# Rescheduling the output stage inside the last head of an attention batch

**Profile.** The page is one execution under the profiler, slowest core; times in us unless marked ns, Lnnn a source line. Parts: engine busy times, 40 slices in busy tenths (PEclk is TensorE's granted clock), DMA queues, the critical chain, the costliest instruction groups (busy, mean ns, idle before and its releaser), DMA issues. The chain is left out here.

```text
span 3876.6 us, 62339 instructions
## 1 busy us (share of the span) xinstructions
PE 3635.1 (94%) x16432; PEld 2880.3 (74%) x16432; DVE 3223.5 (83%) x5438; ACT 2593.5 (67%) x3802; POOL 2665.0 (69%) x1104
## 2 busy tenths in 40 slices
PE   3999999998899999999889999999988999999988
PEld 1788888876578788887657888887765888888866
DVE  6888888887888888888778888888877888888884
ACT  2577777776367777777636777777753777777773
POOL 5677777785367777777446777777735777777772
PEclk8999999998899999999889999999988999999998
DMA  5221222221422221222142222221223222222122
GB/s 217 63 44 41 50 43 43 44 73 66 132 61 45 49 44 41 43 42 79 68 129 47 45 50 45 50 45 39 74 86 105 48 44 50 44 50 43 39 74 76
DMA packets 326332, 239.48 MB, mean 62 GB/s; under 512 B 225616, under 2 KB 250192, under 8 KB 322896
## 3 DMA queue, kind: packets, MB, share of 16 engines
q1 hardware_dynamic: 325968, 235.29, 23.8%
HBM read 86.02 MB, written 56.62 MB: 37 GB/s over the span
## 5 line engine op out<-in xcount | busy, mean ns | idle before, releaser
L437 POOL TENSOR_TENSOR pl<-probs,ph 128x1024 fp32r<-128x1024 f32 x1024 | 2449.5, 2402 | 864.5 <-ACT ph L548 858.2
L686 DVE TENSOR_REDUCE nm<-ps 128x1 f32<-128x512 f32 x2048 | 1387.8, 684 | 331.1 <-PE ps L997 326.8
L544 ACT ACTIVATE probs<-ps 128x512 f32<-128x512 f32 x2048 | 1109.4, 593 | 408.5 <-PE ps L1046 387.1
L548 ACT ACTIVATE ph<-probs 128x1024 fp32r<-128x1024 f32 x1024 | 1085.9, 1060 | 308.4 <-PE ps L1027 302.1
L1026 PE MATMUL ps<-ph,v_hl 128*128 128x512 f32 x2048 | 826.4, 404 | 39.7 <-ACT ot L524 24.2
L1045 PE MATMUL ps<-q_hh,k_hl 128*128 128x512 f32 x2048 | 815.8, 398 | 4.6 <-ACT probs L544 4.4
L1027 PE MATMUL ps<-pl,v_hl 128*128 128x512 f32 x2048 | 811.6, 396 | 0.0
L1046 PE MATMUL ps<-q_lm,k_h 128*128 128x512 f32 x2048 | 811.4, 396 | 0.0
L997 PE MATMUL ps<-k_hl,q_hh 128*128 128x512 f32 x2048 | 700.5, 416 | 51.7 <-DVE nm L686 27.6
L704 DVE TENSOR_TENSOR ps<-ps,probs 128x512 f32<-128x512 f32 x896 | 619.9, 692 | 34.7 <-ACT probs L544 31.7
L708 DVE TENSOR_TENSOR ps<-ps,probs 128x512 f32<-128x512 f32 x896 | 619.5, 691 | 8.6 <-DVE ps L704 0.5
(11 more groups left out here) (102 smaller groups left out, 2733.4 us busy)
## 6 DMA issues: line engine op xcount, KB each, us to landing
q_hh<-rs SPq DMA_DIRECT2D x224, 128.0 KB, 2.4
k_hl<-rs SPq DMA_DIRECT2D x224, 128.0 KB, 2.4
xb<-in_x_dram SPq DMA_DIRECT2D x16, 1024.0 KB, 8.3
w_halves<-w_scratch SPq DMA_DIRECT2D x128, 128.0 KB, 2.6
z_scratch<-xb SPq DMA_DIRECT2D x16, 1024.0 KB, 4.5
vt<-z_scratch SPq DMA_DIRECT2D x64, 256.0 KB, 3.0
out_dram<-vt SPq DMA_DIRECT2D x64, 256.0 KB, 3.2
k_h<-rs SPq DMA_DIRECT2D x112, 128.0 KB, 2.4
```

Source lines behind the costliest of these rows:

```text
L437: nc.gpsimd.tensor_tensor(pl[:, u % 2, :], probs[:, u % 2, :], ph[:, u % 2, :], ALU.subtract).then_inc(pl_ready, 1)
L544: e = nc.scalar.activation(probs[:, u % 2, i * W:(i + 1) * W], ps[:, BANK_S[(2 * u + i + 64 * s) % 3], :], ACT.Exp, scale=SCALE).then_inc( ...
L548: nc.scalar.activation(ph[:, u % 2, :], probs[:, u % 2, :], ACT.Copy).then_inc(ph_ready, 1)
L686: nc.vector.tensor_reduce(nm4[:, q % 2, i, kc:kc + 1], ps[:, BANK_MX[n % 2], :], op=ALU.max, axis=AX.X, negate=True).then_inc(mx_free[n % ...
```

**Timings so far.**

| what | value |
|---|---|
| time, median of 3 (lowest to highest) | 3877.78 us (3872.85 to 3881.66) |
| profiled execution: its own time, its span | 3878.4 us, 3876.6 us |
| mean granted TensorE clock, share of full speed | 0.967 |
| busy share: PE, DVE, ACT, POOL | 94%, 83%, 67%, 69% |
| last head, 3740 to 3750 us: PE, DVE, ACT busy; clock | 7.05, 9.30, 4.62 us; 0.86 |
| last head, 3750 to 3760 us: PE, DVE, ACT busy; clock | 8.84, 7.63, 6.38 us; 0.97 |
| last head, 3770 to 3780 us: PE, DVE, ACT busy; clock | 8.59, 6.23, 9.72 us; 0.83 |
| last head, 3780 to 3790 us: PE, DVE, ACT busy; clock | 7.04, 7.75, 6.96 us; 0.74 |
| normalising group 0 at 3769.30 us, group 1 at 3783.28 us (four operations each) | 1.91 us, 4.00 us |
| one subtraction of GpSimd (`pl`) | 2.40 us |
| exponentials of units 27 and 28 start at | 3792.76 us, 3797.18 us |

**Task.**

```python
x = x + conv_ref(group_norm(x))
# conv_ref, with tokens as rows (2048 x 512), 8 heads of 64:
xn  = layernorm(xp, gamma1, beta1)
q, k, v = split(xn @ w_qkv + b_qkv)
attn = softmax(q @ k.T * scale)          # 2048 x 2048 for each head
o = concat_heads(attn @ v)
o = layernorm(o, gamma2, beta2)          # over the 512 channels of a token
o = o @ w_out + b_out + xn
```

**Change tried.** The statistics of group 0 move from units 12 and 13 to unit 20, those of group 1 from units 20 and 21 to unit 21. The square roots are taken after unit 22 in place of 21. Group 0 is normalised in unit 23 in place of 21, group 1 in units 25 and 26 (two operations each) in place of 25 alone. The eight transposes go from units 22 to 29 to units 24 to 31. ScalarE handles a turned output after the exponentials and the copy of the unit, where it did so ahead of them; the eighth one comes after the last unit.

```diff
 LOAD_OB, LOAD_Z = 5, 14
-OUT_STATS = {UPB * t + LAG + 10 + i: (t, i) for t in range(NT - 1) for i in range(2)}
-OUT_STD = 21
 OUT_EARLY = 2
-OUT_NORM = {OUT_STD + NK * t: t for t in range(OUT_EARLY)}
-OUT_TURN = {OUT_STD + 1 + n: divmod(n, NK) for n in range(OUT_EARLY * NK)}
+OUT_STATS = {20: (0, (0, 1)), 21: (1, (0, 1)), 28: (2, (0,)), 29: (2, (1,))}
+OUT_STD = 22
+OUT_NORM = {23: (0, 0, 4), 25: (1, 0, 2), 26: (1, 2, 4)}
+OUT_TURN = {24 + n: divmod(n, NK) for n in range(OUT_EARLY * NK)}
...
                 for slot, u in turn(b, HEADS // 2 - 1, last_pair=True):
+                    unit(slot, u)
                     if not slot.has_next and u - 1 in OUT_TURN:
                         output_hi(b, *OUT_TURN[u - 1])
-                    unit(slot, u)
                     if not slot.has_next:
                         beside_last(b, u)
 
+                output_hi(b, *OUT_TURN[UNITS - 1])
                 take_output(Slot(b + 1, 0, 0), -1)
...
-            def output_norm(b, t):
+            def output_norm(b, t, first=0, end=4):
                 r = rs2[:, 4 * t:4 * t + 4]
-                dve.wait_ge(std2_ready, b * NT + t + 1)
-                nc.vector.reciprocal(r, r).then_inc(inv2_ready, 1)
-                dve.wait_ge(inv2_ready, b * NT + t + 1)
-                for i in range(4 * t, 4 * t + 4):
+                if first == 0:
+                    dve.wait_ge(std2_ready, b * NT + t + 1)
+                    nc.vector.reciprocal(r, r).then_inc(inv2_ready, 1)
+                    dve.wait_ge(inv2_ready, b * NT + t + 1)
+                for i in range(4 * t + first, 4 * t + end):
                     on = nc.vector.tensor_scalar(ob[:, i, :], ob[:, i, :], mv2[:, i, 0:1], rs2[:, i:i + 1],
                                                  ALU.subtract, ALU.mult)
-                on.then_inc(on_ready, 1)
+                if end == 4:
+                    on.then_inc(on_ready, 1)
...
             def beside_last(b, u):
                 if u in OUT_STATS:
-                    output_stats(b, *OUT_STATS[u])
+                    t, halves = OUT_STATS[u]
+                    for half in halves:
+                        output_stats(b, t, half)
                 if u in OUT_NORM:
-                    output_norm(b, OUT_NORM[u])
+                    output_norm(b, *OUT_NORM[u])
                 if u - 1 in OUT_TURN:
                     output_lo(b, *OUT_TURN[u - 1])
...
+                output_lo(b, *OUT_TURN[UNITS - 1])
                 output_norm(b, 2)
```

**Estimate beforehand.** VectorE was taken to set the pace up to unit 19, ScalarE from unit 22. Early 2.5 plus late 4.2 gave 6.7 us a batch, taken as 5.5: 3877.8 - 4 x 5.5 = 3856 us, between 3843 and 3872.

**Outcome.** Change in run time: +0.82%.

| | before | after |
|---|---|---|
| time, median (lowest to highest) | 3876.04 us (3872.85 to 3881.66, 4 runs) | 3908.09 us (3901.73 to 3915.3, 4 runs) |
| ratio to before, 95% interval | | 1.0082 (1.0059 to 1.0104) |
| span of the profiled execution | 3876.6 us | 3913.4 us |
| mean granted TensorE clock | 0.967 | 0.960 |

The change makes the kernel 32 us slower, 8 us a batch. The instruction counts are the same (62339), so the loss comes from waits and from operations that last longer, not from more operations.

What follows compares the result with a forecast made beforehand.

Steps and rivals of the forecast that it cites:

- all eight turned outputs precede the last exponentials: End of each batch's last head: two fewer turned outputs ahead of the last exponentials would save 2.7 us a batch.
- A gain of 4.2 us a batch: Late part of the last head: 2.7 + 4.3 + 0.7 us won less 3.5 us of new waits.
- The wait behind the first normalising: Scores of unit 25 in the last head would wait 1.5 us more a batch behind group 0's normalising.
- A wait of 4.3 us: Normalising two units ahead of the second group's transposes would remove unit 27's 3.04 us wait and some 1.3 us before it.
- The early gain: Moving statistics from units 12 and 13 to units without maxima would free about 2.5 us a batch.
- The wait for the second group's statistics: With eight statistics in two units, ScalarE would wait 2 us more a batch for the second group's.
- GpSimd's backlog at the end: Before the last head's output copy: GpSimd's backlog, part of a 5.31 us wait, would shrink by 0.7 us.
- The way to a slower kernel: Units 23 to 31 at TensorE's lower clock, 4.4 us each, would cost 9 us a batch; slower by over 0.2%: 0.06.

**Why the prediction was wrong.**

**The main cause of the outcome is the order of ScalarE's turned outputs.** The last head of a batch runs in 32 steps (units). The change lets ScalarE handle a transposed block (a turned output) after a unit's exponentials and copy, where it did so before them. TensorE's next transposes wait for ScalarE to have read the one bank that they write, and the next unit's scores stand behind them in TensorE's order, so ScalarE then waits for scores. TensorE's wait before its transposes that a turned output ended grew from 2.2 to 45.9 us over the kernel. With only this order put back, the changed kernel took 3875.28 us in place of 3908.09 us; the old kernel with only this order changed took 3913.31 us in place of 3879.16 us. Both are 8 to 8.5 us a batch, on average about 1 us for each of eight turned outputs.

**The step that failed: "all eight turned outputs precede the last exponentials; after, six do, which takes 2 x 1.33 = 2.7 us off".** The prediction held that from unit 22 on ScalarE sets the pace, counted ScalarE's busy time in front of the last exponentials and took 3.40 us a unit as ScalarE's own limit, which the order could not change. But ScalarE was busy for only 18.1 of the 29.1 us from unit 26 to the end of the head in the old kernel. The prediction didn't ask who waits for a turned output. The diff's tables and the transposes' wait on the previous turned output were enough to see it. In the changed kernel a unit took 4.39 us even at TensorE's upper clock; with the order put back it took 3.40 us. A gain of 4.2 us a batch was forecast for the late half of the head, from unit 18 to its end. The old kernel took 59.7 us for it, the changed one 72.4 us, and with the order put back it was still 62.9 us: from unit 26 to the end it was faster than the old kernel (25.2 against 29.1 us) and from unit 18 to unit 26 slower by more (37.7 against 30.6 us). Whether two turned outputs fewer in front of the last exponentials save 2.7 us was not tested, as with the order put back only one was fewer.

**The wait behind the first normalising was sized too small.** It was put at 1.5 us a batch more than before. For TensorE's own idle time that was right, 4.82 us in place of 3.44 us; but in the old kernel ScalarE did not wait behind it, as it took square roots meanwhile, and in the new place it waited 5.75 us. Beside two subtractions of GpSimd the four operations took 6.10 us in place of 1.91 us, and TensorE's transposes and the next scores stood behind them. With GpSimd held until the normalising was done, it took 1.9 us, and the kernel 3894.87 us in place of 3908.09 us, 3.3 us a batch. The old kernel's trace held the warning: its second normalising, beside one subtraction, took 4.00 us. The prediction took 1.2 us off its sum for that and kept the short wait in it. The Trainium skill, page "SBUF — State Buffer", section "SBUF: two separate sides", says that VectorE, in operations that use its second port, and GpSimd share a pair of ports that one of them holds for a whole instruction while the other is blocked. The durations agree: four operations of 0.5 us lasted 1.91 us alone, 4.00 us beside one subtraction of 2.4 us and 6.10 us beside two, so each subtraction added 2.1 us, and they were back at 1.9 us when the two were held. The ports themselves no run shows.

**A wait of 4.3 us was put down to the wrong cause.** Normalising the second group two units ahead of its transposes was to remove ScalarE's wait of 3.04 us for the first of them, and 1.3 us just before it. In the old kernel that normalising ended at 3787.28 us, and TensorE's rows show that the transposes were not waiting for it:

```profile
3785.17 0.76 PE L1026 MATMUL ps<-ph,v_hl 128*128 128x512 f32 x1 [2.75 <-ACT ot L524]
...
3790.28 1.09 PE L1108 MATMUL ps<-ident,ob 128*128 128x128 f32 x4
```

TensorE waited 2.75 us for ScalarE's output copy, then worked without a break, at its lower clock, through probabilities times values and the folding up to the transposes. With the order put back ScalarE's two waits there were 1.06 and 0.43 us: TensorE's wait for the copy was 1.35 us, and its clock the upper one.

**The early gain was right in its mechanism and too small in its size.** Taking the first group's statistics out of units 12 and 13, where VectorE sets the pace, was put at 2.5 us a batch and below what VectorE saves. It gave 5.3 us (5.0 to 6.4), while VectorE's busy time in this stretch fell by 3.9 us in the last batch. The wait for scores that it removed was counted; what was not is that TensorE's clock rose with it. In the last batch it went from 0.88 to 1.00, so that the same 98 matmuls took 21.42 us busy in place of 24.89 us; in two others it was 0.93, with 23.1 us busy. The prediction took TensorE there for busy 8 to 10 us of every 10, but in the old kernel it was busy for 7.05 us from 3740 to 3750 us.

**The wait for the second group's statistics was right:** 2 us more was estimated, and ScalarE waited 2.89 us in place of 1.08 us before the second group's square roots.

**GpSimd's backlog at the end was expected to shrink by 0.7 us, and it did, but the time was lost beside it.** Its last subtraction ended 3.1 us after ScalarE's last copy in the old kernel and 2.4 us in the changed one. From the last exponentials to the output copy the old kernel took 7.5 us and the changed one 7.8 to 8.9 us, as two turned outputs now stand there; with the order put back it was 5.9 to 6.2 us.

**The way to a slower kernel that the prediction named came only as a companion.** It was TensorE falling to its lower clock in units 23 to 31, and its figures, 9 us lost less 6.7 won a batch, give 3887 us, not the 3886 us written. From unit 26 to the end of the head the granted clock was 0.74 in every batch of the old kernel and 0.71 to 0.77 in the changed one: the two batches at 0.77 lost 5.2 and 5.4 us there, those at 0.71 and 0.72 lost 6.8 and 6.9 us. So most of this loss came without a lower clock. With the order put back the clock in this stretch was 0.99 or 1.00, so a part of the order's price of 8 us a batch may come by way of the clock; it wasn't separated. The old kernel with only the order changed speaks for a small part: in its last batch the clock in this stretch was 0.82, above the old kernel's 0.74, and the stretch still took 32.0 us in place of 29.1 us. From unit 18 to unit 26 the clock did fall, from 0.94 to between 0.77 and 0.81. With the order put back it was 0.78 to 0.81 there, and that stretch stayed as long as in the changed kernel. With the order put back and GpSimd held it was 0.80 to 0.85; of the 2.6 us by which this stretch is then still longer than in the old kernel, ScalarE's longer wait for the statistics (2.90 us in place of 1.08 us) makes up some 1.8 us.

With the order put back and GpSimd held the changed kernel took 3864.18 us, 15 us under the 3879.16 us of the old one beside it, 3.7 us a batch. The early gain, 4.7 us a batch in that kernel, is more than all of that: the rest of the change, with both faults taken away, moved work within the head and won nothing.

**What to carry to other kernels.**

Before moving an operation behind others on its engine "to get it off the path", look at what it frees and who waits for that: with a single buffer between two engines that run in order, the reader's place in its program sets when the writer's whole queue goes on, scores included. Count a unit as the loop through both engines, not as the busy time of one. And where VectorE's operations have been seen at twice their usual length beside one operation of GpSimd, count how many such operations can run beside them in the new place: here each one added 2.1 us.

**What the runs showed of the hardware.**

VectorE's normalising operations took 1.91 us for four with GpSimd idle, 4.00 us beside one subtraction of 2.3 us and 6.10 us beside two, the same in every batch of the old and the changed kernel within 0.1 us. Ordering the two engines by a semaphore gave 3.3 us a batch (2.8 us with the turned outputs in the old order), although GpSimd then started later.

Taking out short waits of TensorE went with more clock: from unit 10 to unit 18 the mean was 0.88 to 0.94 with the waits for maxima and 0.93 or 1.00 without them. The share of idle time alone does not tell the clock: from unit 26 to the end of the head TensorE idled 5.1 of 29.1 us in the old kernel's last batch, at a clock of 0.74, and 5.7 of 25.1 us in that of the changed kernel with the order put back, at 1.00. These are readings of single executions, with the clock not varied by itself.
